# Four graph layers on eight cores: the opening's small row work moved between engines, one load reordered, one broadcast moved

### Which function is being tuned?

```python
# layer 0: X is (128 graphs, 64 nodes, 512)
Xw = X @ Wv + bv
sj = Xw @ aw[:d, 0];  si = Xw @ aw[d:, 0]
e = leaky_relu(sj[:, None, :] + si[:, :, None] + ab[0], 0.2)
alpha = A * exp(e)
transition = alpha / (sum(alpha, -1, keepdims=True) + 1e-12)
H = 0; Xk = X
for k in range(3):                      # the three "hops"
    H = H + Xk @ Wk[k] + bk[k]
    Xk = einsum('bij,bjd->bid', transition, Xk)
x = layernorm(X + relu(H))
# layers 1 and 2: a three-step GCN, an attention over the adjacency
# layer 3: v = x @ Wv.T, gated by a softmax over the nodes of row sums w of masked scores
x = layernorm(x + softmax(w, axis=1) * v)
```

### Which lines change?

GpSimd no longer touches the bias rows; its first work behind the constants is the low parts of hop 1. The low part of hop 2's first chunk goes to VectorE. The edge constant is a VectorE product of `[8, 128]` operands with a row sum, and a 9-row matmul with ones (the ninth row is ab) that also spreads it over the partitions; ScalarE copies it out of PSUM between the last two high chunks of hop 1. VectorE sums the hop bias rows. The small loads move from ScalarE's queue to SyncE's, and hop 2's chunks are loaded ahead of the last chunk of Wv (EDGE), whose edge weights are split by themselves. The features of pair 1 are split in two pieces, the first 128 columns (the chunk that the first matmuls read) and the rest. In the last layer, the broadcast of pair 0's node weights goes from ahead of `first3(0)` into its middle.

```diff
-        lows_dve = [(HOP0, c) for c in range(C)] + [(HOP2, c) for c in range(1, C)]
+        lows_dve = [(HOP0, c) for c in range(C)] + [(HOP2, c) for c in range(C)]
-        aw_ps = bank[0:2]
+        aw_ps, edge_const_ps = bank[6:8], bank[0][:, 0:1]
@@ SyncE (loads)
-            for c in range(C):
+            sp.dma_start(edge_vectors[:, 0, :], aw0.rearrange("(q n) b -> q (n b)", n=P)).then_inc(s["rows_loaded"], 16)
+            for a in range(2):
+                sp.dma_start(edge_vectors[a * C:(a + 1) * C, 1, :], bv0.rearrange("(q n) -> q n", n=P)) \
+                    .then_inc(s["rows_loaded"], 16)
+            sp.dma_start(sums[2 * C:2 * C + 1, 1:2], ab0.rearrange("(a n) -> a n", a=1)).then_inc(s["rows_loaded"], 16)
+            for c in range(C - 1):
                 load_chunk(HOP1, c)
                 load_chunk(EDGE, c)
+            sp.dma_start(hop_row[:], bk0.rearrange("(o k) n -> o k n", o=1)).then_inc(s["hop_row_loaded"], 16)
+            load_chunk(HOP1, C - 1)
             load(HOP2)
+            load_chunk(EDGE, C - 1)
             load_xT(2)
@@ GpSimd
-            link(nc.gpsimd.tensor_tensor(product, edge_rows[0:1, 0:D], edge_rows[0:1, D:], ALU.add))
-            link(nc.gpsimd.tensor_tensor(product, product, edge_bias_row[0:1, 0:D], ALU.mult))
-            link(nc.gpsimd.tensor_tensor(hop_row[0:1, 0, :], hop_row[0:1, 0, :], hop_row[0:1, 1, :], ALU.add))
-            link(nc.gpsimd.tensor_tensor(hop_row[0:1, 0, :], hop_row[0:1, 0, :], hop_row[0:1, 2, :], ALU.add))
             for c in range(C):
                 low_chunk(HOP1, c)
-            low_chunk(HOP2, 0)
@@ TensorE
+            def broadcast_edge_const():
+                pe.wait_ge(s["edge_sums"], 1)
+                pe.wait_ge(s["rows_loaded"], 16 * 4)
+                rows = slice(0, 2 * C + 1)
+                mm(edge_const_ps, ones[rows, :], sums[rows, 1:2], start=True, stop=True).then_inc(s["rows_mm"], 1)
...
-                        if c == 0:
+                        if p == 1 and c == 0:
+                            pe.wait_ge(s["x0T_lead"], 2)
+                        elif c == p:
                             wait_x0T(p)
                         rows_chunk(hop0_ps[p], p, w_hop0, c, stop=False)
...
                         rows_chunk(hop1_ps[p], p, w_hop1, c, stop=False)
+                    if c == 0:
+                        broadcast_edge_const()
...
                 if p == 0 and part == 0:
-                    pe.wait_ge(s["edge_weights"], 1)
+                    pe.wait_ge(s["const_out"], 1)
+                    before_chunk = lambda c: wait_split(pe, HOP2, c)
+                elif p == 0:
+                    before_chunk = lambda c: pe.wait_ge(s["edge_weights"], 1 if c < C - 1 else 2)
...
-            broadcast_w3(0)
             for p in range(PAIRS - 4):
-                first3(p)
+                first3(p, before_chunk=lambda c: broadcast_w3(0) if p == 0 and c == HALF else None)
@@ ScalarE
-            x0T_high(1)
+            high(feat(1, H)[:, 0:1], xT_raw[:, 1, 0:1], s_xT_loaded[1], 16, s["x0T_lead"])
+            high(feat(1, H)[:, 1:], xT_raw[:, 1, 1:], s_xT_loaded[1], 16, s["x0T_hi"])
...
-            for c in range(C):
+            for c in range(C - 1):
                 high_chunk(HOP1, c)
-                if c == HALF - 1:
-                    # sum of the product row, plus ab, then a DMA of it to 128 partitions
-                    ...
+            high(edge_const, edge_const_ps, s["rows_mm"], 3, s["const_out"])
+            high_chunk(HOP1, C - 1)
@@ VectorE
-            x0T_low(1)
+            low(feat(1, L)[:, 0:1], xT_raw[:, 1, 0:1], feat(1, H)[:, 0:1], s["x0T_lead"], 1, s["x0T_lead"])
+            low(feat(1, L)[:, 1:], xT_raw[:, 1, 1:], feat(1, H)[:, 1:], s["x0T_hi"], 2, s["x0T_lo"])
             for c in range(1, C):
                 low_chunk(HOP0, c)
+            dve.wait_ge(s["rows_loaded"], 16 * 4)
+            ve.tensor_tensor_reduce(out=edge_products[:], in0=edge_vectors[:, 0, :], in1=edge_vectors[:, 1, :], scale=1.0,
+                                    scalar=0.0, op0=ALU.mult, op1=ALU.add, accum_out=sums[0:2 * C, 1:2]) \
+                .then_inc(s["edge_sums"], 1)
             dve.wait_ge(s["rows_mm"], 2)
+            for c in range(C - 1):
+                edge_weight(c)
+            split_edge_weights(slice(0, C - 1))
+            dve.wait_ge(s["hop_row_loaded"], 16)
+            link(ve.tensor_tensor(hop_row[:, 0, :], hop_row[:, 0, :], hop_row[:, 1, :], ALU.add))
+            ve.tensor_tensor(hop_row[:, 0, :], hop_row[:, 0, :], hop_row[:, 2, :], ALU.add).then_inc(s["hop_row_sum"], 1)
             for c in range(C):
-                edge_weight(c)
-            link(ve.tensor_copy(w_edge[:, H], edge_raw[:]))
-            ve.tensor_tensor(w_edge[:, L], edge_raw[:], w_edge[:, H].bitcast(F32), ALU.subtract) \
-                .then_inc(s["edge_weights"], 1)
-            for c in range(1, C):
                 low_chunk(HOP2, c)
+            edge_weight(C - 1)
+            split_edge_weights(slice(C - 1, C))
```

More of the change, by code:

```diff
@@ L47, in build @@
     WARM_UP = 7
-    EDGE_PRODUCT_ROW, HOP_BIAS_ROW = 2, 4
     GROUP_SLOTS = GCN_STEPS * IN_FLIGHT
@@ L86, in build @@
         hop_row = sb("hop_row", [1, 3, D])
-        edge_bias_row = sb("edge_bias_row", [1, D + LINE])
+        edge_vectors = sb("edge_vectors", [2 * C, 2, P])
+        edge_products = sb("edge_products", [2 * C, P])
         edge_raw = sb("edge_raw", [P, C, LINE // C])[:, :, 0:EDGE_COLS]
@@ L193, in build @@
             aw_loaded rows_loaded bias_loaded consts_loaded adj_loaded out_stored
-            tables pool_const w_hi w_lo_dve w_lo_pool dve_setup ones_ready small_ready edge_weights
-            first_row_ready pool_rows edge_sums edge_const_loaded hop_bias_loaded rows_mm
+            tables pool_const w_hi w_lo_dve w_lo_pool dve_setup ones_ready edge_weights
+            first_row_ready hop_row_sum edge_sums x0T_lead hop_row_loaded hop_bias_loaded rows_mm const_out
             set_mm set_hi set_out row_weights qk3_hi qk3_lo key_bias
-            x0T_hi x0T_lo hop2_mm y2_hi y2_lo s_mm diag0 edge_i edge_bc_mm edge_sum edge_lrelu edge_exp
+            x0T_hi x0T_lo hop2_mm y2_hi y2_lo diag0 edge_i edge_bc_mm edge_sum edge_lrelu edge_exp
             alpha0 den0 inv0 trans0 trans0T_mm trans0T_hi trans0T_lo hop1_mm y1_hi y1_lo hop_mm hop_bias
@@ L324, in _ @@
             load(GCN1)
-            sp.wait_ge(s["pool_rows"], HOP_BIAS_ROW)
+            sp.wait_ge(s["hop_row_sum"], 1)
             sp.dma_start(bias_hop[:], hop_row[0:1, 0:1, :].broadcast_to([1, P, D])).then_inc(s["hop_bias_loaded"], 16)
@@ L395, in inv_std @@
                     .then_inc(s_rstd[layer], 1)
[L397 to L406, removed]
-            link(nc.gpsimd.tensor_tensor(product, edge_rows[0:1, 0:D], edge_rows[0:1, D:], ALU.add))
-            pool.wait_ge(s["rows_loaded"], 16 * 3)
-            link(nc.gpsimd.tensor_tensor(product, product, edge_bias_row[0:1, 0:D], ALU.mult))
-            link(nc.gpsimd.tensor_tensor(hop_row[0:1, 0, :], hop_row[0:1, 0, :], hop_row[0:1, 1, :], ALU.add))
-            link(nc.gpsimd.tensor_tensor(hop_row[0:1, 0, :], hop_row[0:1, 0, :], hop_row[0:1, 2, :], ALU.add))
             for c in range(C):
                 low_chunk(HOP1, c)
-            low_chunk(HOP2, 0)
             for p in range(PAIRS):
@@ L506, in first_hop1 @@
                         rows_chunk(hop1_ps[p], p, w_hop1, c, stop=False)
+                    if c == 0:
+                        broadcast_edge_const()
             def hop2_part(p, part):
+                before_chunk = None
                 if p == 0 and part == 0:
-                    pe.wait_ge(s["edge_weights"], 1)
+                    pe.wait_ge(s["const_out"], 1)
+                    before_chunk = lambda c: wait_split(pe, HOP2, c)
+                elif p == 0:
+                    before_chunk = lambda c: pe.wait_ge(s["edge_weights"], 1 if c < C - 1 else 2)
                 elif part == 0:
@@ L516, in hop2_part @@
                     wait(pe, s["edge_i"], p)
[L517 to L520, removed]
+                    pe.wait_ge(s["y2_lo"], y2_count(p - 1))
+                return rows_times(y2_parts[part], p, w_hop2, part_cols[part], before_chunk=before_chunk)
             def hop2(p):
@@ L888, in agg_high @@
                 high(feat(k, H), chunks(agg_ps[k % 2]), s["agg_mm"], k + 1, s["feat_hi"])
-            def load_row(dst, b, loaded):
-                act.dma_start(dst, b.rearrange("(a n) -> a n", a=1)).then_inc(loaded, 16)
-            load_row(edge_bias_row[0:1, 0:D], bv0, s["rows_loaded"])
             act.wait_ge(s["tables"], 2)
             act.dma_start(edge_rows[0:1, :], aw0.rearrange("n b -> b n")).then_inc(s["aw_loaded"], 16)
-            load_row(edge_bias_row[0:1, D:D + 1], ab0, s["rows_loaded"])
-            act.dma_start(hop_row[:], bk0.rearrange("(o k) n -> o k n", o=1)).then_inc(s["rows_loaded"], 16)
             x0T_high(0)
             high_chunk(HOP0, 0)
-            x0T_high(1)
```

(33 more changed lines are left out.)

### Where does the old version spend its time?

One profiled execution on the slowest core, in us unless ns is written; L12 is line 12 of the kernel. 1 busy time (PEld: TensorE's weight loads), 2 busy tenths in 40 slices (PEclk: granted clock), 3 DMA queues, 4 the chain that ended last, 5 costly groups with the idle time before them and its releaser, 6 DMA issues.

```text
span 295.9 us, 4747 instructions; the slowest of 8 cores (295.0 to 295.9 us)
## 1 busy us (share of the span) xinstructions
PE 284.8 (96%) x1678; PEld 251.3 (85%) x1678; DVE 193.4 (65%) x547; ACT 134.4 (45%) x289; POOL 91.0 (31%) x97
## 2 busy tenths in 40 slices
PE   8599999999999999999999999999999999999991
PEld 6389888888888888888888888898989898899991
DVE  5894777668677654766761343774658687777664
ACT  3651413333334636544432247456355645366573
POOL 5850021022121249744810036440104040311102
PEclk9999999999999999999999999999999999999997
DMA  7999998600400500413441000000000000001122
GB/s 157 324 329 162 208 160 197 209 2 27 116 0 2 142 3 0 142 39 106 143 101 43 0 0 2 0 3 0 0 2 0 3 0 2 0 0 38 72 74 106
DMA packets 14336, 21.57 MB, mean 73 GB/s; under 512 B 3557, under 2 KB 4325, under 8 KB 14312
## 3 DMA queue, kind: packets, MB, share of 16 engines
q1 hardware_dynamic: 14016, 21.14, 26.7%
q10 hardware_dynamic: 296, 0.11, 0.2%
HBM read 18.89 MB, written 2.10 MB: 71 GB/s over the span
## 4 chain that ended last, share of the span: by engine, by line
PE 93%; DVE 2%; DMA 2%; ACT 1%; issue 1%; SPq 0%
PE bank L462 61%; PE bank L677 8%; PE bank L576 7%; PE bank L477 5%; PE bank L652 4%; PE bank L456 2%; PE bank L699 2%; DMA xT_raw<-in_xT_dram 2%; DVE w_hop_k L1131 1%; PE bank L750 1%; PE bank L541 1%; DVE featT L1131 1%; DVE xs L1411 0%; PE bank L745 0%; ACT xs L857 0%
## 5 line engine op out<-in xcount | busy, mean ns | idle before, releaser
L462 PE MATMUL bank<-w_hop_q_v_qk,featT 128*128 128x320 f32 (+1 forms) x288 | 57.3, 345 | 0.0
L462 PEld LDWEIGHTS bank<-w_hop_q_v_qk,featT 128*128 128x128 f32 x288 | 45.4, 188 | 3.7
L462 PE MATMUL bank<-w_hop_edge_gcn,featT 128*128 128x256 f32 (+2 forms) x288 | 48.0, 321 | 0.0
L394 POOL TENSOR_TENSOR cols<-cols 128x1 f32<-128x1 f32 x32 | 18.0, 563 | 95.9 <-DVE cols L1151 89.9
L462 PE MATMUL bank<-w_gcn_v,featT 128*128 128x512 f32 x192 | 47.4, 396 | 0.0
L462 PEld LDWEIGHTS bank<-w_hop_edge_gcn,featT 128*128 128x128 f32 x288 | 41.6, 190 | 3.8
L462 PEld LDWEIGHTS bank<-w_gcn_v,featT 128*128 128x128 f32 x192 | 35.1, 188 | 6.8
L1131 DVE TENSOR_TENSOR featT<-bank,featT 128x512 fp32r<-128x512 f32 x32 | 22.0, 687 | 28.5 <-ACT featT L840 28.3
L840 ACT ACTIVATE nodes<-bank 128x512 fp32r<-128x512 f32 (+1 forms) x25 | 14.5, 579 | 44.3 <-DVE cols L1181 17.0
L857 ACT ACTIVATE xs<-xs,cols 128x512 f32<-128x512 f32 (+1 forms) x32 | 25.1, 800 | 19.5 <-DVE cols L1156 19.5
L462 PE MATMUL bank<-w_hop_k,featT 128*128 128x512 f32 x96 | 24.2, 397 | 3.1 <-DVE featT L1131 2.3
(11 more groups left out here) (138 smaller groups left out, 438.2 us busy)
## 6 DMA issues: line engine op xcount, KB each, us to landing
raw<-in_L_gnn_Wk_dram SPq DMA_DIRECT2D x12, 256.0 KB, 7.5
raw<-in_L_gnn_W_dram SPq DMA_DIRECT2D x12, 256.0 KB, 5.4
xT_raw<-in_xT_dram SPq DMA_DIRECT2D x8, 256.0 KB, 8.8
xs<-in_x_dram SPq DMA_DIRECT2D x8, 256.0 KB, 8.8
out_dram<-xs SPq DMA_DIRECT2D x7, 256.0 KB, 2.0
raw<-in_L_gnn_Wv_dram SPq DMA_DIRECT2D x4, 256.0 KB, 7.0
raw<-in_L_gnn_Wq_w_dram SPq DMA_DIRECT2D x4, 256.0 KB, 4.5
raw<-in_L_gnn_Wk_w_dram SPq DMA_DIRECT2D x4, 256.0 KB, 4.2
```

Source lines behind the costliest of these rows:

```text
L394: nc.gpsimd.tensor_tensor(rstd[layer][p], var_eps[layer][p], minus_half, ALU.pow) \
L462: last = mm(dst, featT[:, f % IN_FLIGHT, a, c, :], w[:, b, c, cols], start=c == 0 and i == 0, stop=stop and c == C - 1 and i == 2)
```

### How fast was the old version?

| What | Value |
|---|---|
| time, median of 3 runs | 298.75 us (298.18 to 298.92) |
| the profiled execution's own time | 297.7 us |
| its span in the trace | 295.9 us (cores: 295.0 to 295.9) |
| granted TensorE clock, mean of the core shown | 0.995 |
| busy: TensorE / VectorE / ScalarE / GpSimd | 96% / 65% / 45% / 31% |
| chain that ended last | TensorE 93%, VectorE 2%, DMA 2%, ScalarE 1%, issue 1% |
| xT of pair 1 landed (chain of waits) | 7.74 us |
| first chunk of hop 0 for pair 1 on TensorE | 10.05 us |

### What happened to the run time?

New time over old: 0.9964, so close to no change.

| What | Before | After |
|---|---|---|
| time, median of 6 runs each on the same chip | 298.51 us (298.08 to 298.99) | 297.44 us (297.26 to 297.59) |
| ratio, 95% interval | | 0.9964 (0.9951 to 0.9976) |
| the profiled execution's own time / its span | 297.7 / 295.9 us | 297.26 / 295.5 us |
| mean span of the eight cores in that execution | 295.45 us | 295.13 us |
| chunk 1 of hop 0 starts on TensorE (core shown) | 11.77 us | 9.69 us |

The kernel became 1.07 us faster.

The account below looks back on a forecast made before the run. The prediction took TensorE to bound the kernel nearly everywhere, its start delayed by VectorE's low parts. From 298.75 us it took 1.0 us for the opening and 0.5 us for the last layer: 297.2 us, range 295.9 to 298.5 us.

Parts of the forecast that it names:

- the last layer: Last layer: half of the next product ahead of the broadcast covers its wait on ScalarE, 0.5 us gained.
- The opening: Start up to the edge weights: TensorE's earlier start less the 9-row product and new waiting, about 1.0 us net gain.
- the start of chunk 1 of the first weights: Hop 0: with GpSimd idle, TensorE starts chunk 1 at about 10.15 instead of 11.77 us, 1.6 us gained.
- the price of VectorE's longer list: Last edge weights: about 2.7 us more VectorE work puts them near 23.2 us, TensorE wants them near 22.8: 0.4 us waiting.
- The 9-row product: Edge constant in the opening: this added matmul costs TensorE about 0.2 us.
- The strongest way to the other side: Opening: five small loads delay the loads, VectorE's longer list makes hop 2 wait 2 to 3 us; ends near 299.5 us.

Follow-up runs that it names:

- the opening alone: The whole change without the last layer's part (broadcast ahead of `first3(0)` again), against the kernel before: 299.24 us, 0.9973.
- the last layer's part alone: The kernel before with only the broadcast of pair 0's node weights moved into the middle of `first3(0)`: 299.54 us, 0.9986 of the kernel before.
- the second comparison: The changed kernel, unaltered, timed again in more rounds against the kernel before on a third chip: 297.52 us, 0.9976.

### Why the time fell by 1.07 us and not by the opening's lead

**The main cause of the gain is the last layer.** One broadcast, which waited behind a copy of 0.60 us and a diagonal of 0.36 us on ScalarE, now has half of a product ahead of it on TensorE. That removed 0.37 us of idle time, and the broadcast's two matmuls hold TensorE for 0.17 us instead of 0.43. From the first edge broadcast to the last normalisation the cores became 0.61 us faster (265.76 to 265.15 us, means of eight cores), and with that part alone, on another chip, the mean span of the cores fell from 296.93 to 296.23 us. Forecast: 0.5 us. This step was right. It is the main cause where TensorE's clock was full; on the chip with the lower clock the opening alone measured 0.9973 and the last layer's part alone 0.9986 of the time before, and their intervals overlap.

**The opening gave TensorE 2.1 us and VectorE took it back.** The forecast began with the start of chunk 1 of the first weights: GpSimd's additions were said to slow VectorE's low parts, and their absence to bring 1.6 us. The start moved by 2.08 us, from 11.77 to 9.69, and the three low parts went from 4.05 to 2.12 us. They had not taken 1.35 us each beside GpSimd's additions, as the forecast read them, but 1.76, 1.77 and 0.68: the first beside an addition of rows, the second beside GpSimd's first subtraction for hop 1 (11.29 to 12.76 us), which the change keeps. The rest above 1.6 came with loads that landed sooner on this core (features of pair 1 at 6.27 us instead of 7.74), which the forecast had not. That is mostly this core's luck: over the eight cores ScalarE began on these features at 5.86 to 7.76 us before and at 5.03 to 7.19 after, 6.77 and 6.45 in the mean, and the mean lead at hop 1 was 1.97 us where this core had 2.43. Of the early start itself the quiet of GpSimd is not the only condition: with the row sums back on GpSimd, ahead of its other work, TensorE still began chunk 1 at 9.62 us, as that chunk's load and high part were done only at 8.64.

**The step that failed is the price of VectorE's longer list.** The forecast put 0.4 us of new waiting at the last edge weights, and an opening 1.0 us better. The edge weights were placed well (forecast 23.2 us, measured 23.48), and TensorE's weight loads waited only 0.18 us for them, but TensorE also waited where I had not looked. Its matmuls for a chunk of hop 2 take 0.37 us while VectorE makes a low chunk every 0.6, so three chunks were paced by VectorE, some 0.7 us in all. Behind the edge weights VectorE first did pair 2's features (0.68 us) and then the low part (0.41 us) that TensorE's next product needs, at 24.56 us, 0.40 us after TensorE had run dry. The 9-row product took 0.38 us, not 0.2. Hop 1 and hop 2 took back the lead whole, to within 0.01 us at the first edge broadcast (26.06 and 26.07 us), and the mean core came 0.27 us later (25.44 and 25.71).

VectorE's list was also longer than the forecast's 2.7 us of new work, by time in which GpSimd held it. GpSimd's subtractions for hop 1 now fall on VectorE's short operations: on the core shown the 8 x 128 product took 1.37 us, where it took 0.27 on the other seven, and a copy of six columns 1.26 us, where it took 0.17 on five of them. In that execution each of the eight cores had one such operation beside GpSimd's last subtraction for hop 1, lengthened by 0.9 to 1.1 us; on five of them it was a row sum. That is nearly as much as the 1.35 us of the row sums themselves. It is read from durations; no run moves GpSimd's subtractions away.

That VectorE's list sets a limit was shown by cutting it, on the chip with the lower clock: with the 1.35 us of row sums left out of it the kernel took 0.9924 of the time before, where the two parts of the change, each alone on that chip, multiply to 0.9959. The mean span was 0.52 us below the same estimate for the changed kernel, and the mean first edge broadcast came 0.53 us earlier than with the opening alone. So 0.5 us of the 1.35 came back; on some cores TensorE itself was the limit by then. With the row sums back on GpSimd the mean span was 0.24 us below that estimate. That the order of hop 2's loads is not the limit was shown by putting them behind the last edge chunk again: the mean span rose by 0.17 us only. The loads are not cleared altogether: on seven of the eight cores VectorE's chain of work began at the landing of a chunk of Wv (11.8 to 14.9 us), and it had waited 0.3 to 1.1 us in all for such chunks.

**What the opening is worth lies in the slowest core.** The time is that of the slowest of eight. With the changed kernel the slowest core stood 0.47 us above the mean, before 0.95 (9 and 18 runs). On a chip where the clock in the opening was lower, the opening alone took this excess from 1.40 to 1.02 us and the mean span from 296.93 to 296.50, while the last layer alone left it at 1.51. There single executions scatter by 0.4 to 0.7 us about these means, so the first figures carry the claim. The likely reason, argued from one pair of profiles and not shown by a run of its own: before, a core whose TensorE starts late or runs slower stays late (first edge broadcast up to 28.02 us on that chip); after, the lead is there to be spent (up to 26.52 us).

**The sum.** Forecast 297.2 us, measured 297.44: right in direction and inside the range, with one term too good by 1.0 us in the profiles (the opening) and an effect on the slowest core, about 0.4 to 0.5 us, that the forecast did not have. That it came within 0.24 us is partly luck: the gain was 1.07 us against a forecast of 1.5, the kernel before measured 298.51 us over six runs where the sum began at 298.75, and the missed opening was made up in part by the slowest core. In the second comparison, on another chip, -0.61 for the last layer, +0.3 for the mean core's opening and -0.48 for the slowest core's excess make -0.8 us, against a ratio of 0.9976, or -0.7 us. Only the excess and the change of the mean span, -0.30, were measured there; the last layer's term is carried over from the first pair of profiles (from the first edge broadcast on, the changed kernel took 265.14 us there, as in the first), and the +0.3 is what it leaves. In the first comparison, at -1.07 us, the spans of the single executions before were not kept apart by core, so how the remaining 0.5 us splits is open.

The strongest way to the other side, hop 2 waiting 2 to 3 us for VectorE, came true in its mechanism, with 2.4 us of lead at hop 1 lost by the edge broadcast, but it had only the lead to eat. Of the small loads in front of the weights no harm shows on this core: the first chunk of hop 1 was ready for GpSimd at 10.78 us, before at 11.29. Whether they delay the chunks of Wv, for which the other cores waited, was not tested.

### What carries over to other kernels?

When an engine is given an earlier start, add up what every engine must do until the next point where they meet; here, on the slowest core, VectorE had 15.6 us of work in one piece from 8.85 to 24.42 us, and cutting 1.35 us out of such a list gave the mean core 0.5 us. Count in that sum what a short operation can lose beside the engine that is meant to go idle: here about 1 us on each core. Where the time is that of the slowest of several cores, compare mean spans and the slowest core's excess apart: a fixed saving moves the first, slack against late loads and clocks the second. A single small product that waits on another engine is cheapest to cure by moving it behind work that does not wait.

### What did the runs show of the hardware?

One instruction of GpSimd held a tiny one of VectorE for its whole length. The 8 x 128 product with row sum took 1.37 us beside a GpSimd subtraction that had begun 0.11 us earlier, and 0.27 us in the run where none was under way; the copy of six columns took 1.26 us beside one and 0.17 us on another core, ahead of one. There a row sum was held instead, 1.79 us where the one behind it took 0.68:

```profile
16.09 0.17 DVE L1267 CAST w_hop_edge_gcn<-edge_raw 128x6 fp32r<-128x6 f32 x1
...
16.30 1.32 POOL L394 TENSOR_TENSOR w_hop_q_v_qk<-raw,w_hop_q_v_qk 128x512 fp32r<-128x512 f32 x1 [0.69 <-ACT w_hop_q_v_qk L843]
16.38 1.79 DVE L1287 TENSOR_TENSOR hop_row<-hop_row 1x512 f32<-1x512 f32 x1
18.20 0.68 DVE L1288 TENSOR_TENSOR hop_row<-hop_row 1x512 f32<-1x512 f32 x1
```

The edge weights' products, which read one operand from PSUM, took 0.67 to 0.69 us with and without GpSimd. The Trainium skill, page "SBUF — State Buffer", section "SBUF: two separate sides", says that the pair of ports that VectorE and GpSimd share "is an **exclusive lock**, not a bandwidth split", for two-port modes and for two operands in SBUF. The trace agrees: the product and the row sums, with two operands in SBUF, and the copy were held, and the products with an operand in PSUM were not. That the copy ran in a two-port mode the trace does not show. So taking GpSimd's rows away did not end the contention: each of hop 1's four subtractions can hit whatever short operation on SBUF stands in VectorE's stream at that time, about 1.1 us each for two of them on the slowest core.

On one chip the granted clock of TensorE fell in the opening and came back. These are the stretches from 18 to 24 us of one core there (with the last layer's part alone) and of one on the third chip (the changed kernel again), with the clock behind the busy times (0.84 and 1.00; the two numbers behind it are the share and the GB/s of the DMA):

```profile
18.00:24.00 6.00, 6.00 (x28) 5.08 (x27) 5.79 (x16) 3.15 (x5) 1.62 (x2) 0.84 0.91 291
```

```profile
18.00:24.00 6.00, 5.58 (x32) 4.18 (x30) 5.83 (x15) 3.56 (x6) 0.22 (x1) 1.00 1.01 374
```

With the opening alone, six cores of that chip had 0.81 in this stretch, which lies between the two levels of 1.2 and 2.4 GHz, nearer to the upper. With the last layer's part alone the cores had 0.97 to 1.00 from 30 to 60 us and 1.00 behind it, at a TensorE that was busy for 29.9 to 30.0 of those 30 us. The Trainium skill, page "TensorE: Matmul & The Clock Gate", section "Part 1: The HAM clock gate", names a third state at 13/16 of the clock, which is 0.81; the level agrees with these rows. It also says that this state is held while the load lasts; here the clock came back under an unbroken load, and the measurement decides.
